# First x tile and last results in 256 KB blocks, whole stores elsewhere, update beside projection, a rearranged start and end

### What is the reference?

```python
# x (64, 128, 2048), weights (16, 128, 128), A (64, 2048, 16), B (64, 16, 2048), all float32
W = weights[condition]                              # one 128 x 128 matrix for each batch
x = x + jnp.einsum('bct,bcd->bdt', x, W)            # y
Bx = jnp.einsum('bni,bri->bnr', x, B[adapter_ids])  # rank 16, contracted over the 2048
x = x + jnp.einsum('bnr,bor->bno', Bx, A[adapter_ids])
```

### What does the change do?

The host lays the first x tile out as four contiguous blocks of 128 x 512 (256 KB), and takes the results of the last two batches in such blocks. All loads of x are issued at once, with no waits. Results of batches 0 to 5 are stored whole (1 MB), those of 6 and 7 by group. GpSimd gathers W of batches 0 and 1 first, then A and B of batch 0; later W gathers wait for one group more, and those of A and B for the main groups of batch b-2. TensorE does update(b-2) and the projection of b-1 back to back after group 0 of batch b, and its sum one group earlier. At the end, update(6) comes before the last main group. The last result's group is formed wholly in PSUM: its four main matmuls are done again into a free y bank, the update is added onto them there, and ScalarE copies it out, so that VectorE has three groups left instead of four. The warm-up has 64 matmuls instead of 40.

```diff
@@ -16,29 +16,27 @@
 QUAD = 32
 QUADS = P // QUAD
 HALVES = 2
-WARM_UP = 40
-X_PIECES = (4, 2)
-BY_GROUP = 5
-PROJECT_AT = 1
-SUM_AT = 3
-Z_PIECES = 2
-GATHERS_AHEAD = 2
-X_IN_FLIGHT = 2
-
-
-def build(nc, x, ids_in, w, ab, out):
-    BATCHES, C, T = x.shape
+WARM_UP = 64
+BY_GROUP = 2
+SUM_AT = 2
+
+
+def build(nc, x_first, x, ids_in, w, ab, out, out_last):
+    C, T = x.shape[1:]
+    BATCHES = 1 + x.shape[0]
     CHUNKS = T // P
     CPG = BANK // P
     GROUPS = CHUNKS // CPG
     STEPS = BATCHES * GROUPS
+    WHOLE = BATCHES - BY_GROUP
+    LAST = BATCHES - 1
     R = ab.shape[1] // CHUNKS // 2
     PER_QUAD = CHUNKS // QUADS // HALVES
 
     assert C == P and HALVES * R == QUAD and GROUPS == CPG == QUADS and GROUPS * BANK == T
 
     def x_pieces(b):
-        return X_PIECES[b] if b < len(X_PIECES) else 1
+        return GROUPS if b == 0 else 2 if b == 1 else 1
 
     with ExitStack() as ctx:
         def sb(name, shape, dt=F32):
@@ -93,9 +91,14 @@
         bxt_ready = sem("bxt_ready")
         z_summed = sem("z_summed")
         z_ready = sem("z_ready")
+        z_copied = sem("z_copied")
 
         def group(n):
             return slice(n % GROUPS * BANK, (n % GROUPS + 1) * BANK)
+
+        def z_bank(n):
+
+            return y_ps[STEPS % 2] if n == STEPS - 1 else z_ps[n % GROUPS]
 
         block = ctx.enter_context(nc.Block())
 
@@ -103,27 +106,29 @@
         def _(sp):
             sp.dma_start(ids[:, :], ids_in.broadcast_to((P, 2 * BATCHES))).then_inc(ids_loaded, 16)
 
-            def load_x(b, i):
-                cols = slice(i * T // x_pieces(b), (i + 1) * T // x_pieces(b))
-                sp.dma_start(x_sb[b][:, cols], x[b, :, cols]).then_inc(x_loaded[b][i], 16)
-
             for b in range(BATCHES):
                 for i in range(x_pieces(b)):
-                    if b == 0 and i == 2:
-                        sp.wait_ge(gathers_issued, 1)
-                    if b >= X_IN_FLIGHT:
-
-                        sp.wait_ge(x_loaded[b - X_IN_FLIGHT][x_pieces(b - X_IN_FLIGHT) - 1], 16)
-                    load_x(b, i)
-            stores = 0
-            for b in range(BATCHES):
-                pieces = GROUPS if b >= BATCHES - BY_GROUP else Z_PIECES
-                for i in range(pieces):
-                    cols = slice(i * T // pieces, (i + 1) * T // pieces)
-                    sp.wait_ge(z_ready, b * GROUPS + (i + 1) * GROUPS // pieces)
-                    sp.dma_start(out[b, :, cols], x_sb[b][:, cols]).then_inc(z_stored, 16)
-                    stores += 1
-            sp.wait_ge(z_stored, 16 * stores)
+                    cols = slice(i * T // x_pieces(b), (i + 1) * T // x_pieces(b))
+                    sp.dma_start(x_sb[b][:, cols], x_first[i] if b == 0 else x[b - 1, :, cols]).then_inc(x_loaded[b][i], 16)
+
+            for b in range(WHOLE):
+                sp.wait_ge(z_ready, (b + 1) * GROUPS)
+                sp.dma_start(out[b], x_sb[b][:, :]).then_inc(z_stored, 16)
+
+            def store_group(n):
+                b, g = divmod(n, GROUPS)
+                sp.dma_start(out_last[b - WHOLE, g], x_sb[b][:, group(n)]).then_inc(z_stored, 16)
+
+            for n in range(WHOLE * GROUPS, LAST * GROUPS):
+                sp.wait_ge(z_ready, n + 1)
+                store_group(n)
+
+            sp.wait_ge(z_copied, 1)
+            store_group(STEPS - 1)
+            for n in range(LAST * GROUPS, STEPS - 1):
+                sp.wait_ge(z_ready, n + 1)
+                store_group(n)
+            sp.wait_ge(z_stored, 16 * (WHOLE + BY_GROUP * GROUPS))
 
         @block.tensor
         def _(pe):
@@ -168,6 +173,14 @@
                 nc.tensor.matmul(bxt_ps[:, 0:P], spread[:, :], part_sb[b % 2][:, :],
                                  start=True, stop=True).then_inc(bxt_summed, 1)
 
+            def repeat_last(c):
+
+                k = (GROUPS - 1) * CPG + c
+                if c == 0:
+                    pe.wait_ge(y_copied, STEPS - 1)
+                nc.tensor.matmul(z_bank(STEPS - 1)[:, c * P:(c + 1) * P], x_sb[LAST][:, k * P:(k + 1) * P],
+                                 w_res[LAST % 2][:, :], start=(c == 0), stop=False)
+
             def update(b):
                 pe.wait_ge(bxt_ready, b + 1)
                 if b >= 1:
@@ -175,10 +188,14 @@
                 for i in range(PER_QUAD):
                     for j in range(QUADS):
                         quad = slice(j * QUAD, (j + 1) * QUAD)
-                        mm = nc.tensor.matmul(z_ps[j][:, i * HALVES * P:(i + 1) * HALVES * P],
+                        n = b * GROUPS + j
+                        onto_y = n == STEPS - 1
+                        bank = z_bank(n)
+                        mm = nc.tensor.matmul(bank[:, i * HALVES * P:(i + 1) * HALVES * P],
                                               ab_sb[b][quad, 1, i * P:(i + 1) * P],
                                               bxt_sb[b % 2][quad, :, :].rearrange("p h d -> p (h d)"),
-                                              start=True, stop=True, tile_position=(j * QUAD, 0))
+                                              start=not onto_y, stop=(not onto_y or i == PER_QUAD - 1),
+                                              tile_position=(j * QUAD, 0))
                         if i == PER_QUAD - 1:
                             mm.then_inc(z_summed, 1)
 
@@ -189,18 +206,24 @@
             for n in range(STEPS):
                 b, g = divmod(n, GROUPS)
                 main(n)
+
                 if g == 0 and b >= 2:
                     update(b - 2)
-                if g == PROJECT_AT and b >= 1:
+                if g == 0 and b >= 1:
                     for m in range((b - 1) * GROUPS, b * GROUPS):
                         project(m)
-                if g == SUM_AT and b >= 1:
+                if g == (SUM_AT if b < LAST else SUM_AT - 1) and b >= 1:
                     sum_parts(b - 1)
-            for m in range(STEPS - GROUPS, STEPS):
-                project(m)
-            update(BATCHES - 2)
-            sum_parts(BATCHES - 1)
-            update(BATCHES - 1)
+                if n == STEPS - 2:
+                    update(LAST - 1)
+            for n in range(LAST * GROUPS, STEPS):
+                project(n)
+            for c in range(CPG // 2):
+                repeat_last(c)
+            sum_parts(LAST)
+            for c in range(CPG // 2, CPG):
+                repeat_last(c)
+            update(LAST)
 
         @block.scalar
         def _(act):
@@ -214,12 +237,17 @@
                     act.wait_ge(bxt_summed, b - 1)
                 nc.scalar.activation(part_sb[b % 2][:, :], part_ps[:, 0:P], ACT.Copy).then_inc(part_copied, 1)
 
+            def copy_z(n):
+                act.wait_ge(z_summed, n + 1)
+                nc.scalar.activation(x_sb[LAST][:, group(n)], z_bank(n)[:, :], ACT.Copy).then_inc(z_copied, 1)
+
             for n in range(STEPS):
                 b, g = divmod(n, GROUPS)
                 copy_y(n)
-                if g == PROJECT_AT and b >= 1:
+                if g == 0 and b >= 1:
                     copy_part(b - 1)
-            copy_part(BATCHES - 1)
+            copy_part(LAST)
+            copy_z(STEPS - 1)
 
         @block.vector
         def _(dve):
@@ -238,9 +266,9 @@
                                         half[:, :, None].broadcast_to((P, HALVES, P)), ALU.mult).then_inc(bxt_ready, 1)
 
             def add_z(n):
-                b, j = divmod(n, GROUPS)
+                b = n // GROUPS
                 dve.wait_ge(z_summed, n + 1)
-                nc.vector.tensor_tensor(x_sb[b][:, group(n)], z_ps[j][:, :], y_sb[b][:, group(n)],
+                nc.vector.tensor_tensor(x_sb[b][:, group(n)], z_bank(n)[:, :], y_sb[b][:, group(n)],
                                         ALU.add).then_inc(z_ready, 1)
 
             nc.vector.memset(part_ps[:, 0:P], 0.0).then_inc(part_cleared, 1)
@@ -251,14 +279,13 @@
             nc.vector.tensor_reduce(half[:, :], ident[:, :].rearrange("p (j h r) -> p h j r", j=QUADS, h=HALVES),
                                     AX.XY, ALU.add).then_inc(half_ready, 1)
             dve.wait_ge(half_ready, 1)
-            add_identity(0)
-            add_identity(1)
-            add_identity(2)
+            for b in range(3):
+                add_identity(b)
             for b in range(BATCHES):
                 spread_bxt(b)
                 if b + 3 < BATCHES:
                     add_identity(b + 3)
-                for n in range(b * GROUPS, (b + 1) * GROUPS):
+                for n in range(b * GROUPS, min((b + 1) * GROUPS, STEPS - 1)):
                     add_z(n)
 
         @block.gpsimd
@@ -289,10 +316,15 @@
                                         base=-j * QUAD, pattern=[[0, P // R], [-1, R]],
                                         channel_multiplier=1).then_inc(spread_ready, 1)
             pool.wait_ge(rows_ready, 1)
-            for b in range(BATCHES):
-                if b >= GATHERS_AHEAD:
-                    pool.wait_ge(y_summed, (b - GATHERS_AHEAD) * GROUPS + 1)
```

(21 more changed lines are left out.)

### What does the profiler show before the change?

One profiled execution on the slowest core, in us unless ns is written; L12 is line 12 of the kernel. 1 busy time (PEld: TensorE's weight loads), 2 busy tenths in 40 slices (PEclk: granted clock), 3 DMA queues, 4 the chain that ended last, 5 costly groups with the idle time before them and its releaser, 6 DMA issues.

```text
span 74.5 us, 1636 instructions; the slowest of 8 cores (70.3 to 74.6 us)
## 1 busy us (share of the span) xinstructions
PE 57.3 (77%) x696; PEld 49.8 (67%) x696; DVE 25.9 (35%) x51; ACT 22.2 (30%) x41; POOL 17.5 (23%) x28
## 2 busy tenths in 40 slices
PE   0993299699829999999999999999999997060000
PEld 0991299598727889789779978978988884030000
DVE  0010100120111923581292286205828424939000
ACT  6000033633603055246334504633462341000000
POOL 5668636018004500820550180000000000000000
PEclk9999955999999999999999999999999999996555
DMA  0686999899999799999989999999997992699991
GB/s 0 72 147 162 198 288 347 293 350 288 337 319 233 222 277 330 297 354 321 277 356 398 407 326 227 244 338 381 316 352 239 311 255 76 232 225 246 182 227 23
DMA packets 6518, 19.50 MB, mean 262 GB/s; under 512 B 1008, under 2 KB 1008, under 8 KB 5744
## 3 DMA queue, kind: packets, MB, share of 16 engines
q1 hardware_dynamic: 5616, 16.79, 78.2%
q0 software_dynamic: 896, 2.62, 10.6%
HBM read 11.02 MB, written 8.39 MB: 261 GB/s over the span
## 4 chain that ended last, share of the span: by engine, by line
PE 56%; DMA 13%; issue 12%; DVE 6%; SPq 4%; DVEq 1%
PE y_ps L140 32%; DMA x_sb<-x_dram 13%; PE z_ps L178 12%; PE part_ps L156 10%; DVE x_sb L243 6%; SPq L108 3%; PE bxt_ps L168 2%; DVEq L43 1%; SPq L104 1%; DVE bxt_sb L237 0%
## 5 line engine op out<-in xcount | busy, mean ns | idle before, releaser
L140 PE MATMUL y_ps<-w_res,x_sb 128*128 128x128 f32 x256 | 35.3, 291 | 5.0 <-DVE w_res L230 3.3
L140 PEld LDWEIGHTS y_ps<-w_res,x_sb 128*128 128x128 f32 x256 | 31.8, 200 | 9.1 <-DVE w_res L230 3.7
L209 ACT ACTIVATE y_sb<-y_ps 128x512 f32<-128x512 f32 x32 | 19.0, 597 | 34.8 <-PE y_ps L140 34.8
L243 DVE TENSOR_TENSOR x_sb<-z_ps,y_sb 128x512 f32<-128x512 f32 x32 | 19.9, 683 | 6.1 <-PE z_ps L178 5.8
L267 POOL DMA_INDIRECT w_sb<-w_dram,rows x8 | 7.7, 961 | 23.6 <-PE y_ps L140 22.6
L178 PE MATMUL z_ps<-bxt_sb,ab_sb 32*128 32x256 f32 x128 | 9.2, 400 | 2.5 <-DVE bxt_sb L237 2.5
L156 PE MATMUL part_ps<-y_sb,ab_sb 128*16 128x128 f32 x256 | 9.2, 274 | 0.0
L230 DVE TENSOR_TENSOR w_res<-w_sb,ident 128x128 f32<-128x128 f32 x8 | 2.4, 299 | 19.4 <-DMA w_sb<-w_dram,rows 19.3
L178 PEld LDWEIGHTS z_ps<-bxt_sb,ab_sb 32*128 32x128 f32 x128 | 5.8, 184 | 3.8 <-DVE bxt_sb L237 2.7
L237 DVE TENSOR_TENSOR bxt_sb<-bxt_ps,half 128x256 f32<-128x256 f32 x8 | 3.4, 424 | 14.0 <-PE bxt_ps L168 14.0
L273 POOL DMA_INDIRECT ab_sb<-ab_dram,rows x8 | 7.6, 944 | 2.4 <-issue 2.4
(11 more groups left out here) (8 smaller groups left out, 1.2 us busy)
## 6 DMA issues: line engine op xcount, KB each, us to landing
x_sb<-x_dram SPq DMA_DIRECT2D x6, 1024.0 KB, 7.5
z_dram<-x_sb SPq DMA_DIRECT2D x20, 256.0 KB
z_dram<-x_sb SPq DMA_DIRECT2D x6, 512.0 KB
x_sb<-x_dram SPq DMA_DIRECT2D x4, 256.0 KB
x_sb<-x_dram SPq DMA_DIRECT2D x2, 512.0 KB
w_sb<-w_dram,rows POOLq DMA_INDIRECT x8, 6.6
ab_sb<-ab_dram,rows POOLq DMA_INDIRECT x8, 8.4
ids<-ids_dram SPq DMA_DIRECT2D x1, 8.0 KB, 2.9
```

What stands on the lines that cost most here:

```text
L140: mm = nc.tensor.matmul(y_ps[n % 2][:, c * P:(c + 1) * P], x_sb[b][:, k * P:(k + 1) * P], w_res[b % 2][:, :], start=True, stop=True)
L209: nc.scalar.activation(y_sb[n // GROUPS][:, group(n)], y_ps[n % 2][:, :], ACT.Copy).then_inc(y_copied, 1)
L243: nc.vector.tensor_tensor(x_sb[b][:, group(n)], z_ps[j][:, :], y_sb[b][:, group(n)], ALU.add).then_inc(z_ready, 1)
```

### What were the times without the change?

| quantity | value |
|---|---|
| median of 3 runs, us (lowest to highest) | 79.13 (77.02 to 79.58) |
| the profiled execution's own time, us | 76.65 |
| its span on the slowest core, us | 74.5 (cores 70.3 to 74.6) |
| TensorE busy | 57.3 us, 77% |
| VectorE / ScalarE / GpSimd busy | 25.9 / 22.2 / 17.5 us |
| moved by DMA | 19.50 MB, mean 262 GB/s |
| chain that ended last | PE 56%, DMA 13%, issue 12%, DVE 6% |

### Faster or slower?

Slower: a run takes 4.5% more time than it did.

| | before | changed |
|---|---|---|
| median of 4 runs, us (lowest to highest) | 78.07 (76.10 to 79.58) | 80.29 (79.49 to 80.52) |
| ratio to the kernel before, undisturbed runs (95% interval) | | 1.045 (1.029 to 1.061) |
| the profiled execution's own time, us | 76.65 | 79.49 |
| spans of the 8 cores, us | 70.3 to 74.6 | 73.2 to 77.4 |

A forecast was written before the change was run, and what follows sets the result against it. TensorE was taken as the limit in the middle, so only start (1 us) and end (3.3 us) could gain: 4.3 us off 77, about 73, with some allowance for slower runs 73.8 us, range 71.8 to 76.8.

The forecast's parts named there:

- the first W comes 1 to 2 us later, and the start as a whole gains 1 us: Start: loads of x compete with the first gather, W 1 to 2 us later; batch 0 about 2 us shorter; gain 1 us.
- the second W is asked for 1.2 us sooner, and the later gathers cost nothing: Start: second W, before at 14.69 us, asked for 1.2 us earlier; later gathers given no cost in the sum.
- its way to lose: Unthrottled 8 MB of x hold first W 5 us more, later gathers past their batches: about 80 us; slower chance 0.04.
- the end, 3.3 us: End: shorter wait before last update 2.3, quicker update 0.9, three additions not four 0.6, repeated matmuls minus 0.5: 3.3 us.
- the change takes nothing off TensorE's work in the middle: Middle, 21.39 to about 60 us: TensorE is the limit at some 6.4 us a batch, and its work stays the same.
- the warm-up runs to 8.9 us and batch 0 takes 4.5 us on a clock that stays up: Start: warm-up to about 8.9 us instead of 6.2; batch 0 at full clock 4.5 us instead of 6.6.

### Why was the prediction wrong, and what the time came from?

The forecast was 73.8 us, 4% under the kernel before; the change measured 1.045 of it, with the profiled runs at 79.49 against 76.65 us. **The main cause is that the gathers of W arrive late.** Two edits do it together: the loads of x, 8 MB issued at once, bring the first W over 4 us later, and the gathers, turned round and asked for later, bring the third W late. With the gathers put back alone the ratio was 1.001 (0.991 to 1.010); with the waits on the loads put back alone about 1.01 (one undisturbed run); with both put back 0.98 (one undisturbed run); and with the first x tile read in rows as well 0.968 (0.955 to 0.980), an undisturbed 73.6 to 74.0 us. The forecast gain of the end was real and was paid away at the start.

- **Step: the first W comes 1 to 2 us later, and the start as a whole gains 1 us. This failed.** The start lost 5.8 us on the median core. From its gather's issue to VectorE the first W took 8.4 to 8.9 us on the eight cores, before 3.9 to 4.9. The first main matmul moved from 8.9 to 13.2 us (medians). Taking the same two waits out of the kernel before moved it from 8.9 to 12.6 us and cost 1.024 (1.010 to 1.037): the loads at once do it by themselves. The signs were in the trace of the kernel before: its second W took 8.0 us (asked for at 6.67, used at 14.69), behind A and B and with the loads in full flow, and 4.0 us was the time of a gather ahead of which only two pieces of 256 KB had been issued. The Trainium skill, page "DMA: Bandwidth & Descriptors", section "Queues, rings and completion order", says that each DMA engine takes turns between the queues it has work for, a packet at a time. The traces agree in that W does get through while megabytes of x are queued, but in 8.4 to 8.9 us where it took 3.9 to 4.9 us with the loads held back.

- **Step: the second W is asked for 1.2 us sooner, and the later gathers cost nothing. The first half held, the second failed.** The second W was asked for 1.4 us behind the first instead of 2.6, and TensorE waited neither for it nor for x at batch 2, as forecast. The later gathers stood in the sum at nothing, without a reason. The third W was asked for one group later and behind 256 KB of A and B. It took 8.4 to 9.3 us (before 5.6 to 7.1), and TensorE waited for it 1.3 to 3.1 us on every core. With W asked for ahead of A and B instead, at the same group of TensorE, it took 6.6 to 7.5 us, and batch 2 began at 26.4 instead of 28.6 us: the order explains most of this wait. That kernel still stood at 1.026 (1.014 to 1.037); W was still asked for late there, and A and B later than in the changed kernel, and the two are not separated. The forecast had named this outcome as its way to lose, the first W 5 us late and later gathers past their batches, about 80 us, at a chance of 0.04; the median came out at 80.29 us.

- **A chain that was not seen.** VectorE's program has the addition of the identity for batch b+3 ahead of the final additions of batch b. A late W therefore holds up results that do not need it. The chain that ended last, on core 4 of the changed kernel:

```profile
32.83 6.80 DMA w_sb<-w_dram,rows
...
39.66 0.14 DVE w_res L258
...
39.87 0.83 DVE x_sb L271 x2
...
42.34 0.34 DVE bxt_sb L265
...
42.73 1.15 PE z_ps L194 x16
```

  A gather asked for at 32.83 ends in an update on TensorE at 42.73. TensorE waited 1.21 us there, part of what made that core's batches 2 to 7 take 32.6 us where the quickest took 30.3; the other cores of this kernel show no such wait over 0.4 us. With the waits on the loads put back and the gathers left late, every core had such waits, 0.4 to 1.6 us each, and the stretch took 32.9 us on the median core; with both put back it took 30.6.

- **Step: the end, 3.3 us. This held, 0.4 us short.** TensorE's wait ahead of the last update went, 2.47 us before and 0.33 us of its weight loads after. From batch 7's first copy to the end the median core took 18.3 us before and 15.4 us after, 2.9 us less, and 15.5 to 15.7 us in all six experiments that kept the new end. The edits to the end were not tried one by one.

- **Step: the change takes nothing off TensorE's work in the middle. Slightly wrong, in its favour.** On the cores without a wait a batch took 6.26 us before and 6.06 us after. Five batches give 1.0 us; 0.9 was measured. That it is the update and the projection standing side by side, with one change of matmul kind less, is likely and was not tested alone.

- **Step: the warm-up runs to 8.9 us and batch 0 takes 4.5 us on a clock that stays up. It did not come.** The longer warm-up ended at 7.4 us, and TensorE then stood for 8.4 us on the slowest core. The granted clock fell to its lower level (0.5 of full) in three slices, and the first two groups took 1.9 us each instead of the 1.0 us of full clock; behind the wait for the third W it fell once more. (The forecast read the start from core 3 and the clock's slices from core 2; on both, ScalarE's first two copies stand 1.71 us apart, the spacing at the lower level.) With the first W in time the step was sound: with waits and gathers put back and x in rows the slowest core shows no fall there and two groups took 2.05 us, and with waits and gathers put back three cores took 4.0 us for the whole of batch 0.

- **Not thought of: the layout of the first x tile.** In all six kernels that read it in 256 KB blocks the ids, which the first gather needs, were in use before 4.2 us on some cores and only after 5.3 us on others; in the three that read rows, by 4.7 us on all. In the changed kernel three cores had them at 6.0 to 6.3 us and began 2.2 to 2.8 us behind the other five, the slowest core among them. The time is that of the slowest core, and late ids start it late. With waits and gathers put back, going from blocks to rows gave 0.987 of the time, by three undisturbed runs against one.

- **Not settled: the second W.** Even with waits and gathers put back TensorE waited 2.0 to 4.9 us for the second W on five cores, and batch 2 began at 25.2 us against 22.8 us in the kernel before; with x in rows as well the wait was 1.3 to 3.5 us and batch 2 began at 23.6 us. No run changed the second gather alone.

Sum on the median core: start +5.8 us, middle -0.9, end -2.9, together +2.0. The arithmetic of the end was right, to 0.4 us; the forecast fell on the start, where it took the removal of two waits for a freedom and not for what kept a small gather quick.

### What carries over to other kernels?

A wait that holds bulk loads back can be what keeps a small, urgent transfer quick. Before taking it out, compare in the trace how long that small transfer takes when the queues are quiet and when they are full; here 4 and over 8 us, and the start of the kernel hung on it. Ask for what the next step needs first and soon, ahead of the larger transfer that is needed later, and look at which in-order engine will stand in front of it when it is late: its other work waits too.

### What did the runs show of the hardware?

- The gather of a first W (128 rows of 512 B) took 2.6 to 5.3 us from issue to use with at most two 256 KB pieces of x issued ahead of it, and 6.4 to 10.0 us with all the loads issued at once, over all kernels and cores.
- The 8 KB load of the ids, issued ahead of every load of x, took 2.6 to 3.9 us from issue to use with rows behind it. With contiguous 256 KB blocks behind it, it took either 2.8 to 3.4 us or 4.6 to 5.6 us, core by core. Why it falls into two groups was not settled.
- Loads that are all in flight delay the small transfer, but the large ones are then not waited for: with all loads at once in the kernel before, TensorE began 3.7 us later and batch 2 only 2.0 us later, and no core waited for x at batch 2.
- ScalarE's copies of the first two main groups stood 0.89 us apart on cores where TensorE's granted clock was at its upper level and neither engine waited, and 1.71 us apart on cores where it was at the lower one.
